# Copying both halves of an expert's first-layer weights on ScalarE instead of one each on ScalarE and VectorE

### Which function is being tuned?

```python
def _moe(tokens, router_w, w1, b1, w2, b2):
    probs = softmax(tokens @ router_w.T)
    rw, re = top_k(probs, 2)                       # two experts per token
    rw = rw / maximum(rw.sum(-1, keepdims=True), 1e-12)
    combine = zeros((N, E)).at[arange(N)[:, None], re].set(rw)
    out = tokens
    for e in range(E):
        h = gelu(tokens @ w1[e] + b1[e], approximate=False)
        y = h @ w2[e] + b2[e]
        out = out + combine[:, e:e + 1] * y
    return out

x = x + gnn(layernorm(x), adj, ...)
x = x + ffn(layernorm(x), ...)
```

### What was edited?

ScalarE copies both halves of the weights, the low one right behind the high one and with the same expert number and the same wait for the slot. VectorE's copies are gone. ScalarE waits once, ahead of its first copy, until all low halves of the weights have been made, as VectorE and TensorE did already.

```diff
             def scalar_experts(act):
                 act.activation(gelu_once[:], ident[:, 0:1], ACT.Gelu)
                 act.wait_ge(table_ready, 3)
+                act.wait_ge(experts_split, 2 * E)
...
                     act.copy(now1[:, s % 2, 0], w12_hi[:, bass.ds(e, 1), 0, :].bitcast(F32).rearrange("p o n -> p (o n)")).then_inc(now1_hi, 1)
+                    act.copy(now1[:, s % 2, 1], w12_lo[:, bass.ds(e, 1), 0, :].bitcast(F32).rearrange("p o n -> p (o n)")).then_inc(now1_lo, 1)
...
-                def w1_lo(j, s):
-
-                    e = expert(dve, j)
-                    if not early(j, 2):
-                        dve.wait_ge(h_psum, j - 1)
-                    dve.tensor_copy(now1[:, s % 2, 1], w12_lo[:, bass.ds(e, 1), 0, :].bitcast(F32).rearrange("p o n -> p (o n)")).then_inc(now1_lo, 1)
-
...
                     if more >= 2:
                         x_lo(j + 2, s + 2)
-                        w1_lo(j + 2, s + 2)
...
-                w1_lo(0, 0)
-                w1_lo(1, 1)
                 x_lo(0, 0)
```

### Where does the old version spend its time?

The page is one execution under the profiler, slowest core; times in us unless marked ns, Lnnn a source line. Parts: engine busy times, 40 slices in busy tenths (PEclk is TensorE's granted clock), DMA queues, the critical chain, the costliest instruction groups (busy, mean ns, idle before and its releaser), DMA issues. The chain is left out here.

```text
span 1460.9 us, 38262 instructions
## 1 busy us (share of the span) xinstructions
PE 1379.8 (94%) x9726; PEld 1250.2 (86%) x9727; DVE 1175.4 (80%) x3608; ACT 1037.6 (71%) x2134; POOL 950.1 (65%) x1075
## 2 busy tenths in 40 slices
PE   6999999999999999999999997599999999999991
PEld 5988888888888888888888886499999999999991
DVE  5889989989989988988988887677778766776671
ACT  4677777777777777777777776477777777777770
POOL 3435555656656556646655656588888888888886
PEclk9999999999999999999999998699999999999996
DMA  7534344434434444433433432498888898888875
GB/s 240 209 110 143 129 135 143 131 135 140 135 131 139 139 131 132 146 131 126 152 129 120 160 104 89 141 173 152 148 147 152 137 148 145 145 143 141 139 108 63
DMA packets 146292, 203.11 MB, mean 139 GB/s; under 512 B 14326, under 2 KB 103305, under 8 KB 146249
## 3 DMA queue, kind: packets, MB, share of 16 engines
q0 software_dynamic: 52560, 75.73, 29.2%
q1 hardware_dynamic: 93508, 126.77, 28.4%
q10 hardware_dynamic: 182, 0.15, 0.1%
HBM read 110.12 MB, written 92.48 MB: 139 GB/s over the span
## 5 line engine op out<-in xcount | busy, mean ns | idle before, releaser
L1366 POOL DMA_INDIRECT out_rows<-y,token x270 | 425.2, 1575 | 93.7 <-issue 44.5
L436 POOL DMA_INDIRECT rows_dram<-rows,slot x256 | 261.0, 1019 | 105.6 <-issue 104.1
L402 POOL TENSOR_SCALAR var_eps<-mv 128x4 f32<-128x4 f32 x64 | 12.5, 195 | 252.5 <-DVE x L923 157.1
L1501 PE MATMUL bank<-xT_hi,now 128*128 128x256 f32 x540 | 164.1, 304 | 2.9 <-DVE xT_lo L1464 2.9
L511 ACT ACTIVATE qk_hi<-bank,bias_qkv 128x512 fp32r<-128x512 f32 x128 | 88.1, 688 | 105.1 <-PE bank L1079 105.1
L1503 PE MATMUL bank<-xT_hi,now 128*128 128x256 f32 x540 | 152.7, 283 | 0.0
L1501 PE MATMUL bank<-w_hi,h_hi 128*128 x540 | 152.5, 282 | 0.0
L1502 PE MATMUL bank<-xT_lo,now 128*128 128x256 f32 x540 | 152.2, 282 | 0.0
L1502 PE MATMUL bank<-w_lo,h_hi 128*128 x540 | 152.1, 282 | 0.0
L1503 PE MATMUL bank<-w_hi,h_lo 128*128 x540 | 151.7, 281 | 0.0
L1077 PE MATMUL bank<-v_hi,w_hi 128*128 128x256 f32 x512 | 148.9, 291 | 0.0
(11 more groups left out here) (229 smaller groups left out, 4821.3 us busy)
## 6 DMA issues: line engine op xcount, KB each, us to landing
xrow<-rows_dram SPq DMA_DIRECT2D x135, 272.0 KB, 3.4
adj_t<-in_adj SPq DMA_DIRECT2D x32, 1024.0 KB, 5.9
x_norm<-in_x SPq DMA_DIRECT2D x32, 512.0 KB, 3.9
x_res<-in_x SPq DMA_DIRECT2D x32, 512.0 KB
out_rows<-x SPq DMA_DIRECT2D x32, 512.0 KB, 2.9
out_rows<-y,token POOLq DMA_INDIRECT x270
w_lo<-in_L_ffn_w SPq DMA_DIRECT2D x16, 256.0 KB, 5.6
rows_dram<-rows,slot POOLq DMA_INDIRECT x256, 2.4
```

The source lines that it names most:

```text
L436: pool.indirect_dma_start(rows_dram, bass.IndirectOffsetOnAxis(ap=slot[:, q, k, t:t + 1], axis=0), rows[:, q, t, :], None).then_inc(scatte ...
L1366: pool.indirect_dma_start(out, bass.IndirectOffsetOnAxis(ap=token[:, s, t:t + 1], axis=0), y[:, s, t, :], None, compute_op=ALU.add).then_i ...
L1501: pe.matmul(dst, a_hi, b_hi, start=start, stop=False)
```

### How long did it take before?

| | |
|---|---|
| time, median of 3 | 1462.36 us (1461.82 to 1463.18) |
| profiled execution, its own time | 1462.59 us |
| its span in the trace | 1460.9 us |
| busy: TensorE / weight loads | 1379.8 (94%) / 1250.2 (86%) |
| busy: VectorE | 1175.4 (80%) |
| busy: ScalarE | 1037.6 (71%) |
| busy: GpSimd | 950.1 (65%) |
| mean granted TensorE clock | 0.979 of full speed |

### Faster or slower?

Change in run time: -0.32%.

The changed kernel takes 1459.49 us (median of 20; 1457.37 to 1462.78), the kernel before 1463.83 us in as many runs beside it. The ratio is 0.9968 with a 95% interval of 0.996 to 0.9977: about 4.7 us, or 0.32%, faster. The two profiled executions have spans of 1460.9 us before and 1457.8 us after.

The account below looks back on a forecast made before the run. The prediction took GpSimd's scatters to set the pace of the expert stage. Shorter scatters (-3 us) and a later start of the stage (+0.6) summed to -2.4 us, or 1459.9 us, range 1457.4 to 1463.6.

Parts of the forecast that it names:

- the largest chance: Whole kernel: 0.49 for a time within 0.2% of before, against 0.36 for faster and 0.15 for slower.
- That GpSimd paces the stage: Expert stage: 270 scatters keep GpSimd busy 425.25 of 509.1 us, with 0.31 us between them; a block costs 3.74 us.
- That ScalarE keeps up: Expert stage: ScalarE's 362.65 us become about 446 with 0.62 us more per block; it just keeps up, nothing won or lost.
- The slower end that was named: Expert stage: with ScalarE gaps of 0.6 us per block its 3.97 us round paces, 27 us more, 1489 us; slower had 0.15.
- What the copies cost the scatters: Expert stage: some 3 us of the scatters' excess over 1.56 us each comes from VectorE's copies and goes away with them.
- The start of the stage: Before the first row block's copy: ScalarE waits for VectorE's last split, then makes four copies; 0.2 to 1 us later, say 0.6.

### Why was the prediction right in its direction and short in its size?

It forecast a gain of 2.4 us, 1459.9 us, and the kernel came out at 1459.49, within the range given. That the two figures lie so close is luck: the forecast was reckoned from 1462.36 us, and beside the changed kernel the one before took 1463.83. Against that the gain is about 4.7 us by the ratio (0.23% to 0.40%, or 3.4 to 5.9 us), twice the forecast; the largest chance had gone to a change of less than 0.2%, and that was wrong.

**The main cause.** GpSimd's scatters set the pace of the expert stage, and some of them were lengthened by VectorE's copies of the weights. Without these copies the 270 scatters take 420.8 us instead of 425.2, and the idle time ahead of them is unchanged (94.3 and 93.7 us). With a copy put back on VectorE, its result unused and ScalarE still making both, the kernel took 1461.61 us against 1461.82 for the kernel before, run beside it; with a sum over the same elements in its place, which kept VectorE longer than the copy (0.68 us instead of 0.45 on average), it took 1458.16; with a copy of twice the length, 1473.83. So it is VectorE's copy within SBUF, the on-chip memory, and neither VectorE's load nor ScalarE's new share, that costs. The Trainium skill, "SBUF — State Buffer", section "Who interferes with whom", says that VectorE shares a pair of SBUF ports with GpSimd, that a copy in a two-port mode holds it, and that a reduction on this chip never does; the copies and the sum here agree (31 scatters over 1.6 us in the kernel before, 1 with the sum). The runs show which instructions hold a scatter and when they let go; that it is a port that they share, no run here shows.

**That GpSimd paces the stage: right.** The gap ahead of a scatter is 0.30 us before and after, and what came off the scatters came off the stretch from the first to the last: 508.99 to 504.64 us, 4.35 us for 4.4 us of busy time.

**That ScalarE keeps up: right, with more room than reckoned.** 446 us of busy time were forecast for it in this stretch, and 418.14 of 507.10 were measured. The forecast added 0.62 us per copy as if each stood alone, but a copy right behind another starts 0.53 us after it, and with the other overlaps each of the 131 copies in this stretch added only 55.5 / 131 = 0.42 us. The slower end that was named, ScalarE as the pacer at 1489 us, did not come. (Its 2.75 us of work per block is a little high too: 362.65 us over 135 blocks is 2.69.)

**What the copies cost the scatters: the step that was mis-sized.** It was put at some 3 us, read from one scatter that began during a copy and from a part of the excess over 1.56 us. The copies held scatters at a second moment too: those that a copy overlapped near their end finished 0.08 to 0.09 us after it, 1.1 us in all, beside 3.5 us of holds at the start. Together that is 4.6 of the 5.1 us of excess in the trace before; 0.7 us of excess is left in the trace after, so 4.4 us went where 3 had been put. Assigning only a part was caution without a row behind it: a look at each long scatter for what else ran at its start and at its end would have given the full sum.

**The start of the stage: right in kind, 0.42 us instead of 0.6.** ScalarE's wait for the last of the split weights and its four copies made the first row block's copy late by 0.33 us and the first product by 0.42 us after its transposes. The forecast of 0.2 to 1 us did not follow from its own terms: 929.57 us, the end of the splitting, and 2.5 us of copies give 932.07, ahead of the 932.24 at which the row block's copy had begun. In the trace after, the first copy begins 0.96 us after the splitting ends (930.27 to 931.23), which the forecast left out, and the four copies take 2.08 us and not 2.5. That 0.6 lies near the measured loss is luck.

With both terms as measured the sum would have been -4.4 + 0.4 = -4.0 us, a gain that lies within the 3.4 to 5.9 us of the ratio's interval.

### What carries over to other kernels?

Where GpSimd issues indirect DMAs without a pause and sets the pace, look for its instructions that take longer than the usual one and lay the VectorE instructions beside them, at both ends. A copy from SBUF to SBUF on VectorE cost there what its meetings with the scatters added up to, and a longer copy cost more than in proportion: 3.8 us for 0.43 us copies and 15.2 us for 0.69 us ones, 135 of each. So such copies belong on an engine with time left, or perhaps in short pieces, which was not tried. Idle time on VectorE tells nothing of this cost, since VectorE was never the bottleneck.

### What did the runs show of the hardware that was not expected?

A scatter is open to a hold only at its start and near its end. In the kernel before, 36 copies began 0.15 to 0.8 us into a scatter, and none of those scatters took over 1.56 us. It goes both ways, for a scatter also holds copies, at three points. Copies that began within 0.04 us of its start took up to 0.50 instead of 0.42 us. Of the 23 that began 0.52 to 0.85 us into a scatter, 22 ended 0.27 us ahead of its end, however early they had begun, and took up to 0.76 us. Those that began 1.23 to 1.34 us into one ended 0.22 us behind its end. One of the second and one of the third kind, in the kernel before (the scatters take their usual time):

```profile
1043.23 1.55 POOL L1366 DMA_INDIRECT out_rows<-y,token  x1 [0.30 <-issue]
1043.76 0.76 DVE L1443 CAST now<-w_lo 128x512 fp32r x1
...
1060.20 1.56 POOL L1366 DMA_INDIRECT out_rows<-y,token  x1 [0.30 <-issue]
1061.45 0.53 DVE L1443 CAST now<-w_lo 128x512 fp32r x1
```

The Trainium skill, in the same section of "SBUF — State Buffer", has the loser blocked for the winner's whole instruction. For a scatter as the holder the traces differ from that: 22 copies began 0.15 to 0.50 us into a scatter, took 0.41 to 0.43 us and ended beside it. The sums that were put in the copies' place took 0.67 to 0.69 us wherever in a scatter they began.

A subtraction with both operands in SBUF holds a scatter as well. The attention's scatters usually take 0.96 us; the one that began during the last four subtractions of the weights' halves (after the change they ran from 927.79 to 930.27 us, and it began at 928.40) took 2.70 us, and 2.72 before, ending 0.83 to 0.84 us after the last of them. The same shows on a smaller scale earlier in the attention: in the kernel before, eight scatters that began with 0.21 to 0.30 us left of one such subtraction took 1.04 to 1.14 us, and they too ended 0.83 to 0.84 us after it. The same section of the Trainium skill expects a two-operand instruction to contend only with GpSimd instructions that read SBUF. That a scatter reads its row numbers there would fit, but no run here took that apart.
